# Masks 0 and 1 loaded ahead of W's second and third chunk, and a bias loaded as rows and turned by VectorE

## The edit

SP issues mask 0 ahead of W's second chunk and mask 1 ahead of its third. A tile `bias_rows` of 128 x 32 is cleared by POOL, ahead of the identity; ACT waits for that and loads the bias into it as four DMAs of 8 rows of 128 bytes; DVE, as its first instruction, transposes it in blocks of 32 x 32 into `bias_col`, which has now 32 columns, 8 of them used. `round_h(0)` waits for the transpose and not for the DMAs.

```diff
--- before.py
+++ after.py
@@ -59,7 +59,8 @@
         ident = sb("ident", [P, P], F32)
         WT = sb("WT", [P, K, D], F32)
         coeffs = sb("coeffs", [P, B], F32)
-        bias_col = sb("bias_col", [P, K], F32)
+        bias_rows = sb("bias_rows", [P, SQ], F32)
+        bias_col = sb("bias_col", [P, SQ], F32)
         ids_row = sb("ids_row", [1, B], I32)
 
         natural = sb("natural", [P, RING, D], F32)
@@ -90,7 +91,9 @@
 
         ids_loaded = sem("ids_loaded")
         coeffs_loaded = sem("coeffs_loaded")
+        bias_cleared = sem("bias_cleared")
         bias_loaded = sem("bias_loaded")
+        bias_turned = sem("bias_turned")
         ident_steps = sem("ident_steps")
         natural_loaded = [sem(f"natural_loaded{i}") for i in range(RING)]
         early_loaded = [sem(f"early_loaded{i}") for i in range(2)]
@@ -279,10 +282,10 @@
 
             load_W(0)
             load_x(0, 0)
+            load_mask(0)
             load_W(1)
-            load_mask(0)
+            load_mask(1)
             load_W(2)
-            load_mask(1)
             load_mask(2)
             load_x(1, 0)
             load_mask(3)
@@ -359,6 +362,7 @@
                 pool.wait_ge(w_hi_done, g + 1)
                 subtract_w_hi(nc.gpsimd, g).then_inc(w_pooled, 1)
 
+            nc.gpsimd.memset(bias_rows[:, :], 0.0).then_inc(bias_cleared, 1)
             nc.gpsimd.memset(ident[:, :], 0.0).then_inc(ident_steps, 1)
             pool.wait_ge(ident_steps, 1)
             nc.gpsimd.affine_select(out=ident[:, :], in_=ident[:, :], compare_op=ALU.not_equal, fill=1.0, base=0,
@@ -588,7 +592,7 @@
 
             def round_h(b):
                 if b == 0:
-                    act.wait_ge(bias_loaded, DMA * GRP)
+                    act.wait_ge(bias_turned, 1)
                     act.wait_ge(first_done, slot_of(0, K - 1) + 1)
                 elif b == 1:
                     act.wait_ge(first_done, OPEN)
@@ -614,11 +618,11 @@
             nc.scalar.dma_start(coeffs[:, :], coeff.rearrange("(a b) -> a b", a=1).to_broadcast([P, B])
                                 ).then_inc(coeffs_loaded, DMA)
             nc.scalar.dma_start(ids_row[:, :], ids.rearrange("(a b) -> a b", a=1)).then_inc(ids_loaded, DMA)
-            with nc.allow_non_contiguous_dma(reason="4 KiB of bias, once"):
-                for a in range(GRP):
-                    nc.scalar.dma_start(bias_col[a * SQ:(a + 1) * SQ, :],
-                                        bias[a * Q:(a + 1) * Q].rearrange("(u j) -> j u", j=SQ)
-                                        ).then_inc(bias_loaded, DMA)
+            act.wait_ge(bias_cleared, 1)
+            for a in range(GRP):
+                nc.scalar.dma_start(bias_rows[a * SQ:a * SQ + K, :],
+                                    bias[a * Q:(a + 1) * Q].rearrange("(u j) -> u j", j=SQ)
+                                    ).then_inc(bias_loaded, DMA)
             copy_WT(0)
             round_x(0, 0)
             sign(0)
@@ -775,6 +779,8 @@
                                                    in1=h_hi[:, b % 2, u, :].bitcast(F32), op0=ALU.add,
                                                    op1=ALU.subtract).then_inc(h_done, 1)
 
+            dve.wait_ge(bias_loaded, DMA * GRP)
+            nc.vector.transpose(bias_col[:, :], bias_rows[:, :]).then_inc(bias_turned, 1)
             dve.wait_ge(coeffs_loaded, DMA)
             rest_x(0, 0)
             add_sum(0)
```

## What the kernel has to compute

```python
# x: (8, 256, 1024) f32, W: (1024, 1024), b: (1024,), mask: (8, 1024, 1024) int32
# coeff: (8,), weight: (8, 1024, 1024), adapter_ids: (8,)
sign = 2 * mask - 1
h   = x + x @ W.T + b + (x @ sign) * coeff[:, None, None]
out = h + einsum('bsi,boi->bso', h, weight[adapter_ids])
```

## Baseline

| | us |
|---|---|
| median of 3 runs | 395.27 |
| lowest and highest run | 394.53, 395.9 |
| span of the profiled execution | 395.4 |
| busy in it: PE, DVE, ACT, POOL | 384.0, 349.1, 259.2, 72.8 |

### One profiled run, no edit

One profiled execution on the slowest core, in us unless ns is written; L12 is line 12 of the kernel. 1 busy time (PEld: TensorE's weight loads), 2 busy tenths in 40 slices (PEclk: granted clock), 3 DMA queues, 4 the chain that ended last, 5 costly groups with the idle time before them and its releaser, 6 DMA issues.

```text
span 395.4 us, 7309 instructions
## 1 busy us (share of the span) xinstructions
PE 384.0 (97%) x2472; PEld 350.3 (89%) x2472; DVE 349.1 (88%) x343; ACT 259.2 (66%) x321; POOL 72.8 (18%) x89
## 2 busy tenths in 40 slices
PE   7889999999999999999999999999999999999996
PEld 6779999978899999999999999999999999999885
DVE  0698789999998999999999999899999999998930
ACT  2798668666664886767655886767755785765521
POOL 1121120112003040222204030221203032031100
PEclk9989999999999999999999999999999999999999
DMA  7999975859999999999999989999998999954411
GB/s 190 382 361 301 236 207 184 221 185 225 276 230 213 233 231 253 222 229 254 254 251 206 249 223 240 226 235 252 254 257 207 227 220 257 228 142 143 152 53 53
DMA packets 105432, 88.59 MB, mean 224 GB/s; under 512 B 50610, under 2 KB 91570, under 8 KB 105394
## 3 DMA queue, kind: packets, MB, share of 16 engines
q1 hardware_dynamic: 99552, 79.72, 82.9%
q10 hardware_dynamic: 5842, 8.40, 6.1%
HBM read 79.70 MB, written 8.39 MB: 223 GB/s over the span
## 4 chain that ended last, share of the span: by engine, by line
PE 77%; DVE 12%; DMA 5%; ACT 3%; issue 1%; SPq 1%
PE second_ps L477 39%; PE first_ps L446 36%; DMA masks<-in_mask_Bx4096x_ik_dram 5%; DVE natural L754 2%; DVE masks L738 2%; DVE h_lo L774 2%; ACT masks L547 2%; PE second_ps L446 1%; DVE w_lo_right L174 1%; DVE M_lo L746 1%; DVE w_lo_left L174 1%; SPq L266 1%; PE turn_ps L409 1%; DVE x_lo L763 1%; DVE w_lo_right L746 1%
## 5 line engine op out<-in xcount | busy, mean ns | idle before, releaser
L446 PE MATMUL first_ps<-x_lo,M_hi 128*128 128x256 f32 x416 | 118.0, 284 | 1.1 <-DVE M_lo L746 1.1
L446 PE MATMUL first_ps<-x_hi,M_hi 128*128 128x256 f32 x416 | 117.7, 283 | 0.0
L446 PE MATMUL first_ps<-x_hi,M_lo 128*128 128x256 f32 x416 | 117.7, 283 | 0.0
L562 ACT CAST M_hi<-masks 128x1024 fp32r<-128x1024 f32 (+1 forms) x57 | 57.7, 1011 | 66.7 <-DVE masks L738 61.8
L738 DVE SCALAR_TENSOR_TENSOR masks<-masks,coeffs,WT 128x1024 f32<-128x1024 f32 x60 | 76.7, 1279 | 8.6 <-ACT masks L547 7.6
L446 PEld LDWEIGHTS first_ps<-x_lo,M_hi 128*128 128x128 f32 x416 | 79.7, 192 | 2.6 <-issue 0.8
L446 PEld LDWEIGHTS first_ps<-x_hi,M_hi 128*128 128x128 f32 x416 | 79.7, 192 | 0.9
L446 PEld LDWEIGHTS first_ps<-x_hi,M_lo 128*128 128x128 f32 x416 | 79.7, 192 | 0.0
L356 POOL TENSOR_TENSOR natural<-natural,ident 32x128 f32<-32x128 f32 x62 | 38.5, 622 | 221.2 <-DMA natural<-in_L_cond_weight_dram 127.5
L754 DVE STREAM_TRANSPOSE natural<-natural 128x1024 f32<-128x1024 f32 x62 | 76.0, 1233 | 0.0
L746 DVE TENSOR_TENSOR M_lo<-masks,M_hi 128x1024 fp32r<-128x1024 f32 (+1 forms) x57 | 68.6, 1205 | 1.6 <-ACT M_hi L562 1.5
(11 more groups left out here) (93 smaller groups left out, 569.6 us busy)
## 6 DMA issues: line engine op xcount, KB each, us to landing
natural<-in_L_cond_weight_dram SPq DMA_DIRECT2D x248, 128.0 KB, 4.0
masks<-in_mask_Bx4096x_ik_dram SPq DMA_DIRECT2D x60, 512.0 KB, 6.0
out_dram<-out_sb ACTq DMA_DIRECT2D x32, 256.0 KB, 4.3
x_nat<-in_x_dram SPq DMA_DIRECT2D x160, 32.0 KB, 3.9
W_nat<-in_L_cond_W_dram SPq DMA_DIRECT2D x8, 512.0 KB, 9.9
x_nat<-in_x_dram SPq DMA_DIRECT2D x4, 512.0 KB, 6.1
natural<-in_mask_Bx4096x_ik_dram SPq DMA_DIRECT2D x4, 512.0 KB, 11.3
natural<-in_x_dram SPq DMA_DIRECT2D x2, 512.0 KB, 9.0
```

Of the source, the lines that this page charges most:

```text
L446: done = nc.tensor.matmul(acc(b, u), left, right, start=(k == 0 and u % 2 == 0 and j == 0), stop=(k == K - 1 and u % 2 == 1 and j == 2))
L562: done = nc.scalar.copy(part.rearrange("p u (a j) -> p a u j", j=SQ), whole[:, :, u0:u0 + part.shape[1], :])
```

## Measured

New time over old: 0.9937, so faster.

| | before | changed |
|---|---|---|
| median of 20 runs each, us | 398.18 | 393.77 |
| lowest and highest, us | 394.53, 404.46 | 393.08, 397.98 |
| ratio | | 0.9937 [0.9909, 0.9965] |
| measured again beside the last experiments: median, us | 395.45 (16 runs) | 393.69 (12 runs) |
| ratio then | | 0.9959 [0.9941, 0.9977] |

The change makes the kernel faster, by 0.6% in the first measurement and 0.4% in the second; the intervals overlap. The kernel before varies much more than the changed one, and in the first measurement half of its 20 runs took more than 398.9 us, which is why its median there is nearly 3 us above that of the second.

A forecast was written before the change was run, and what follows sets the result against it. PE was taken as the bound, busy 384.0 of 395.4 us, with gains only in the opening's waits: 0.7 us from the bias's DMA load, the order's 0.26 absorbed, other terms nothing, giving 394.6 us; range 393.5 to 395.9.

The forecast's parts named there:

- the twelfth mask's sign: ScalarE's sign of that mask, at 49.38 us before, was to come at 48.7; the forecast is wrong if it doesn't move.
- So the landing still ends last, and its 0.7 is passed on: Before PE's product at 53.91: PE ready by 53.1, the twelfth mask's landing gives 53.2, so 0.7 us is gained.
- I take 0.7, the mean: DMA queue between 6 and 11 us: the bias's 4-byte elements cost every engine 0.7 us, within bounds of nothing and 1.4.
- 0.26 later: Opening: by the new order, ScalarE's copy of W's third chunk starts at 16.54, not 16.28, and PE's fourth chunk moves likewise.
- PE would stop more than 0.84 us there: At PE's product now at 53.91: an earlier landing gains at most PE's 1.1 us of waits less 0.26.
- rival B: More than the queue: clock's fall after 25.73 stays away, PE ready 1.1 us earlier, queue gives 1.4: 393.9 us; chance 0.19.
- the profiled execution's 395.4 gives 394.7: Sum: 0.7 us off the profiled 395.4; with the runs' median 0.1 below it, the forecast is 394.6.
- A: Clock falls in PE's longer wait (1.65 us) before W's second chunk, slowing the filling transposes: 396.7 us; chance 0.09.
- C: Transfers hidden anyway: nothing gained from the queue, PE's 0.26 taken up: 395.3 us; chance 0.22 together with D.
- D: Bias landing after 12.5 us holds VectorE's queue, mask 0 summed as late as now: 395.3 us; chance 0.22 together with C.

The follow-up runs named there:

- the filled wait: 14 transposes of the identity in PE's wait ahead of W's fourth chunk, against the bias as rows, old order, 64 bytes of pad: 391.12 us, ratio 0.9900.

## Review

### Why the prediction was right and wrong

The measured time, 393.77, lies in the range, and the kernel got faster, as forecast. But the forecast was 0.7 us, within what counts as no change (chance 0.72), and the gain is 1.6 to 2.5 us, 0.4 to 0.6%. That the number came out near has some luck in it, as the steps below show. The prediction had also named signs of being wrong, and one of them came: the copy of W's third chunk was to be at 16.5 and not before 16.3, and it came at 15.63, and at 15.85 in the changed kernel with 32 bytes of pad. The clock did not fall before 17 us, and the twelfth mask's sign moved, to 45.96 and not to 48.7.

**"So the landing still ends last, and its 0.7 is passed on".** This step fell short most. The start of PE's unbroken part tells what the opening is worth (one profile each, us):

| natural starts at a multiple of | old bias, old order | old bias, new order | rows, old order | rows, new order |
|---|---|---|---|---|
| 32 | 103.84 | 102.41 | | 100.85 |
| 64 | 102.35 | | 100.71 | 100.54, 100.60 |

The lines that are not shown elsewhere, at 32 with the new order alone:

```profile
102.41 0.39 PE L446 MATMUL first_ps<-x_lo,M_hi 128*128 128x256 f32 x1 [0.51 <-DVE M_lo L746]
```

At 64, with neither edit and with the rows alone:

```profile
102.35 0.39 PE L447 MATMUL first_ps<-x_lo,M_hi 128*128 128x256 f32 x1 [0.51 <-DVE M_lo L747]
```

```profile
100.71 0.39 PE L450 MATMUL first_ps<-x_lo,M_hi 128*128 128x256 f32 x1 [0.51 <-DVE M_lo L750]
```

At either place the bias as rows brings it 1.6 us forward, not 0.7. Two things were mis-sized. The elements held W's third chunk up by 1.1 us at the remainder of the kernel before and not by 0.7 (next point). And the landings behind were taken to move with a queue that is never empty, although SP issues each later mask only when VectorE has freed its place. In the chains of the two kernels at a multiple of 64 in the old order, first with the old bias and then with the rows, the mask that sets the rest is issued 1.15 us earlier, after earlier steps of VectorE, and then takes 0.49 us less to land:

```profile
45.82 0.63 DVE w_lo_right L747
46.45 9.63 DMA masks<-in_mask_Bx4096x_ik_dram
...
56.11 1.06 ACT masks L548
```

```profile
44.76 0.54 DVE w_lo_right L750
45.30 9.14 DMA masks<-in_mask_Bx4096x_ik_dram
...
54.46 1.06 ACT masks L551
```

So 0.7 at the first chunks became 1.65 here. The prediction also let the twelfth mask, signed at 49.38, set the rest. The 9.94 us of the earlier trace rows end at 57.57 and are those of a later mask, signed at 57.59.

**A term put at nothing.** The new tiles move all others in SBUF. The sum took the durations of the transfers as fixed, but even the first chunk of W, which the change doesn't touch, was there 0.64 us earlier (6.14 against 6.78), and with the old bias and order at the changed kernel's place at 6.17. In the changed kernel this is a small share: with both edits in, the place is worth 0.25 to 0.3 us of the opening (100.85 against 100.54 and 100.60) and 0.7 in the medians, with overlapping intervals; alone it gave a ratio of 0.9985 [0.9953, 1.0017]. The table has 1.5 us for the place, or 1.4 for the order, whichever is taken first from the 103.84 of before, and nearly nothing for both when taken last. Since that one profile is late by 1.8 us, no share of the 3.3 us can be given to either. How the 1.8 us of the medians divide is open too: the steps' intervals overlap.

**"I take 0.7, the mean".** Near, and too small at the remainder of the kernel before. In the new order with that remainder the rows brought W's third chunk 1.11 us forward (14.92 to 13.81); at a multiple of 64 in the old order 0.75 (13.11 to 12.36); at one of 256 0.38 (11.76 to 11.38). At the same place, the second load of the small elements made W's fourth chunk come 0.63 us later (22.72 against the 22.09 above). All lie within the prediction's bounds of 0 and 1.4. GpSimd's timeline of the kernel with the bias twice:

```profile
22.72 0.83 POOL L371 TENSOR_TENSOR W_nat<-W_nat,ident 128x128 f32<-128x128 f32 x1 [9.28 <-DMA W_nat<-in_L_cond_W_dram]
```

Of the kernel before with 224 bytes of pad, then of the one with the bias as rows in the old order:

```profile
6.17 0.45 POOL L371 TENSOR_TENSOR W_nat<-W_nat,ident 128x128 f32<-128x128 f32 x1 [4.69 <-DMA W_nat<-in_L_cond_W_dram]
...
13.11 0.82 POOL L371 TENSOR_TENSOR W_nat<-W_nat,ident 128x128 f32<-128x128 f32 x1 [2.94 <-DMA W_nat<-in_L_cond_W_dram]
```

```profile
12.36 0.89 POOL L374 TENSOR_TENSOR W_nat<-W_nat,ident 128x128 f32<-128x128 f32 x1 [2.62 <-DMA W_nat<-in_L_cond_W_dram]
```

And in the new order with the remainder of the kernel before, with the old bias and with the rows:

```profile
14.92 0.45 POOL L370 TENSOR_TENSOR W_nat<-W_nat,ident 128x128 f32<-128x128 f32 x1 [2.69 <-DMA W_nat<-in_L_cond_W_dram]
```

```profile
13.81 0.46 POOL L375 TENSOR_TENSOR W_nat<-W_nat,ident 128x128 f32<-128x128 f32 x1 [2.63 <-DMA W_nat<-in_L_cond_W_dram]
```

What it is worth in the end hangs on what else bounds the opening: 0.9967 against 0.9985 at a multiple of 64, 0.9903 against 0.9911 at one of 256, and, with the new order at a multiple of 32, 0.9981 against 1.0028. The prediction's estimate of 0.67 from the Trainium skill, DMA: Bandwidth & Descriptors, was as good as the row's 0.69, and as far from 1.11.

**"0.26 later", the copy of W's third chunk.** Right in mechanism, and its size is near. It is told apart from the place and the bias by the two kernels at a multiple of 64 with the bias as rows. The kernel with the old order, beside the changed kernel's 10.00 and 15.63 above:

```profile
10.56 1.06 ACT L551 ACTIVATE masks<-masks 128x1024 f32<-128x1024 int32 x1 [0.39 <-DMA masks<-in_mask_Bx4096x_ik_dram]
...
14.88 1.00 ACT L546 COPY WT<-turn_ps 128x1024 f32<-128x1024 f32 x1
```

Sign(0) gains 0.56 us by the order, and the copy loses 0.75; at a multiple of 256 it loses 0.44 (14.96 against 14.52). The forecast's 0.26 had the bias's 0.7 taken off, so it had 0.96 for the order by itself: the loss was somewhat less. No run shows the order as a gain that is clear of noise: 1.0028 alone; 0.9959 against 0.9967 at 64, where the medians favour it by 1.3 us and the start of PE's unbroken part by 0.1 to 0.2; 0.9927 against 0.9903 at 256. That PE's later waits take the delay up fits the starts at 64, where the waits exist. At 256, where they are gone, the lower groups are 0.7 us apart.

**"PE would stop more than 0.84 us there".** Too small a cap. The opening gave 3.3 us in the two profiles. The cap had PE's stretch from 25.73 on start 0.26 later. It started 0.64 earlier, at 25.09, as the whole opening did, and the clock's fall of the earlier trace rows (at least the 1.1 us of rival B) was in the profile of before and not in the changed one. PE's timeline of the changed kernel there, after the same wait:

```profile
25.09 1.06 PE L413 MATMUL turn_ps<-ident,W_nat 128*128 128x128 f32 x8 [1.86 <-DVE h_lo L767]
```

**"the profiled execution's 395.4 gives 394.7".** The span was taken for the time. 1.8 us lie around it, so the profiled execution of before was a run of about 397.2 us and not one near the median. This did the forecast in us no harm, since it was put back on the runs' median (395.27 - 0.7 = 394.6 either way). But the waits that the sum was worked out from, and the fall of the clock among them, were those of a late execution.

**The rivals.** A was real but in another kernel: with the new order and the old bias, after a wait of 2.24 us, and there the median was 1.1 us above that of before. In the changed kernel the same wait was 1.52 us, and the clock held in its profiles there. B, more than the queue, was the nearest in size: 393.9. Its reason, a clock that doesn't fall after the wait before 25.73, is seen in the pair of profiles, but it can't explain the medians: in 52 of the 77 runs of the kernel before in the three later sessions the clock was 0.999 or 1.0 anyway. So B's number was in part luck. C and D fell: the transfers weren't hidden, and the bias was there in time. The transpose's 0.21 us (0.1 forecast) and the memset's 0.12 cost nothing, as forecast.

### What to carry to other kernels

A change that adds or grows a small tile also moves every tile behind it: compare the starting bytes of the big transfers' targets before and after, and first try the old kernel with an unused tile of the same size. Start the tiles that large transfers fill at multiples of 256 bytes; 32 unused bytes were worth 0.9% here, more than the whole change. Then measure each edit alone at the same place: of the two edits here one was worth a little as long as the transfers were the bound, and for the other no gain was shown, and once rather a loss. And before working out a sum from a profile, compare its execution with the median of the runs: the one used here was 1.8 us late.

### What the runs showed of the hardware

The share of the DMA engines' time for the same 48 to 49 MB was 91.0 to 94.0% with the tiles' start in SBUF at a multiple of 32 bytes, 87.9 to 92.8% at one of 64 and 78.2 to 81.4% at one of 256, with VectorE's transposes at the same mean (1233 and 1232 ns) at both ends. The granted clock fell after waits of PE of 2.24, 2.05 and 1.9 us in some executions, and waits of 2.05 and 1.9 us in others left it alone. A transfer issued at 209.5 us that landed late, in a kernel whose DMA engines were over 90% busy, cost 3.8 us with the fall of the clock that followed.

The best version of the runs is the kernel before with the bias as rows and 64 bytes of pad, old order (391.16; with the filled wait 391.12), 2.5 us below the changed kernel and 4.3 below the kernel before. The kernel before with nothing but 32 bytes of pad (391.44) is not told apart from it.
